# Final stage of an eight-core attention kernel: router products of tiles 1 to 3 ahead of the second half of the first feed-forward tile

## The diff under test

`route` of tile 1 moves ahead of the last tile's variance, `route` of tiles 2 and 3 ahead of the second half of the first tile's `first`. That half leaves PLAN and becomes the first entry of CHUNKS, so every later entry moves back by one place among the rounds: there are 19 instead of 18, in ten groups of two instead of nine. The last group, now behind the tenth and last count round, holds `turn` (3, 1) alone.

```diff
-PLAN = [("route", 0, 0), ("project", 3, 0), ("centre", 3, 0), ("variance", 3, 0), ("first", 0, 0), ("route", 1, 0),
-        ("first", 0, 1), ("route", 2, 0), ("route", 3, 0)]
-CHUNKS = [("second", 0, 0), ("first", 1, 0), ("first", 1, 1), ("turn", 0, 0), ("second", 1, 0), ("turn", 0, 1),
+PLAN = [("route", 0, 0), ("project", 3, 0), ("centre", 3, 0), ("route", 1, 0), ("variance", 3, 0), ("first", 0, 0),
+        ("route", 2, 0), ("route", 3, 0)]
+CHUNKS = [("first", 0, 1), ("second", 0, 0), ("first", 1, 0), ("first", 1, 1), ("turn", 0, 0), ("second", 1, 0), ("turn", 0, 1),
           ("first", 2, 0), ("turn", 1, 0), ("first", 2, 1), ("turn", 1, 1), ("second", 2, 0), ("turn", 2, 0),
           ("first", 3, 0), ("turn", 2, 1), ("first", 3, 1), ("turn", 3, 0), ("second", 3, 0), ("turn", 3, 1)]
```

## The computation

```python
def _L0_ffn_ref(x, attention_mask, wr, br, w1, b1, w2, b2):
    weights = (jnp.einsum('bsd,do->bso', x, wr) + br)[..., 0]
    k = max(1, int(CAPACITY * s)); kk = k - 1
    _, idx = jax.lax.top_k(weights, k)
    sel_idx = idx[:, :kk]
    sel = jnp.take_along_axis(x, sel_idx[:, :, None], axis=1)
    h = jax.nn.gelu(jnp.einsum('bkd,dh->bkh', sel, w1) + b1)
    y = jnp.einsum('bkh,hd->bkd', h, w2) + b2
    w_sel = jnp.take_along_axis(weights, sel_idx, axis=1)
    y = y * w_sel[..., None]
    return jnp.zeros_like(x).at[batch_idx, sel_idx].set(y) + x
...
h = h + _L0_attn_ref(_layernorm(h), ...)
h = h + _L0_ffn_ref(_layernorm(h), ...)
```

## The kernel as it stood

| what (core 0, the slowest, 665.4 us of span; the profiled execution took 667.72 us) | |
|---|---|
| spans of the 8 cores | 658.6 to 665.4 us |
| attention's last work on TensorE ends | about 597 us |
| all router products done | 624.95 us |
| first count summed by TensorE | from 626.03 us |
| second count summed | from 632.44 us |
| granted TensorE clock, 602 to 616 us | 0.50 |
| the same, 618.6 to 625 us | 1.00 |
| the same, 626 to 629.7 us | 0.50 |
| the same, 632.6 to 654.6 us | 1.00 |
| TensorE busy in 640 to 650 us | 9.17 us of 10 |
| first scaling of the chosen tokens | 656.82 us |

### Its profile

The page is one execution under the profiler, slowest core; times in us unless marked ns, Lnnn a source line. Parts: engine busy times, 40 slices in busy tenths (PEclk is TensorE's granted clock), DMA queues, the critical chain, the costliest instruction groups (busy, mean ns, idle before and its releaser), DMA issues. The chain is left out here.

```text
span 665.4 us, 13485 instructions; the slowest of 8 cores (658.6 to 665.4 us)
## 1 busy us (share of the span) xinstructions
PE 585.7 (88%) x5455; PEld 209.0 (31%) x5455; DVE 512.3 (77%) x603; ACT 453.0 (68%) x923; POOL 100.1 (15%) x176
## 2 busy tenths in 40 slices
PE   4999975779898989898999999999999999984992
PEld 1223422324332323232232332233333333332551
DVE  0456668977998999999999999999999743207376
ACT  1356334334786878888888888999889888772361
POOL 8004213124201202020010110010010010013101
PEclk9999896666998999999999999999999989995797
DMA  8900433300200000000000000000000020000001
GB/s 236 325 4 1 93 60 68 65 4 1 51 23 5 2 6 2 5 3 5 1 7 1 2 6 1 2 6 2 1 7 1 2 88 1 2 2 24 0 1 50
DMA packets 11709, 19.48 MB, mean 29 GB/s; under 512 B 2824, under 2 KB 9624, under 8 KB 11520
## 3 DMA queue, kind: packets, MB, share of 16 engines
q1 hardware_dynamic: 11216, 17.90, 10.5%
q10 hardware_dynamic: 432, 0.72, 0.5%
HBM read 14.86 MB, written 3.66 MB: 28 GB/s over the span
## 5 line engine op out<-in xcount | busy, mean ns | idle before, releaser
L1252 ACT ACTIVATE probs<-scores 128x512 f32<-128x512 f32 (+5 forms) x784 | 372.4, 538 | 100.0 <-PE scores L1295 90.7
L451 DVE TENSOR_REDUCE part_max<-max_scores 128x2 f32<-128x1024 f32 (+3 forms) x378 | 393.3, 1103 | 19.5 <-PE max_scores L376 12.1
L1325 PE MATMUL out_acc<-probs,v_keys 128*32 128x256 f32 (+3 forms) x2928 | 226.5, 382 | 0.4 <-POOL probs L1194 0.4
L376 PE MATMUL max_scores<-k_rows,q_rows 64*128 64x512 bf16 (+5 forms) x784 | 149.0, 378 | 26.5 <-DVE part_max L451 24.9
L1295 PE MATMUL scores<-q_rows,k_rows 64*128 64x512 bf16 (+5 forms) x784 | 162.4, 361 | 5.6 <-ACT probs L1252 4.6
L1295 PEld LDWEIGHTS scores<-q_rows,k_rows 64*128 64x128 bf16 (+1 forms) x784 | 55.0, 95 | 106.8 <-ACT probs L1252 85.2
L1325 PEld LDWEIGHTS out_acc<-probs,v_keys 128*32 128x32 f32 x2928 | 58.1, 109 | 95.7 <-issue 64.5
L376 PEld LDWEIGHTS max_scores<-k_rows,q_rows 64*128 64x128 bf16 (+1 forms) x784 | 37.7, 95 | 117.9 <-DVE part_max L451 80.3
L1194 POOL TENSOR_SCALAR_AFFINE_SELECT probs<-probs 128x256 f32<-128x256 f32 (+1 forms) x104 | 41.7, 404 | 170.1 <-ACT probs L1252 170.0
L880 DVE TENSOR_TENSOR gated<-gate,image_then_tokens 128x448 f32<-128x448 f32 x36 | 23.8, 706 | 34.5 <-ACT gate L830 30.6
L1154 POOL CAST max_split<-row_max 128x16 bf16<-128x16 f32 x12 | 2.4, 198 | 256.7 <-DVE row_max L424 256.7
(11 more groups left out here) (171 smaller groups left out, 339.0 us busy)
## 6 DMA issues: line engine op xcount, KB each, us to landing
image_then_tokens<-in_x SPq DMA_DIRECT2D x4, 754.0 KB, 14.6
image_then_tokens<-in_x SPq DMA_DIRECT2D x4, 580.0 KB, 12.9
q_rows<-q_parts_dram SPq DMA_DIRECT2D x36, 56.0 KB
consts<-in_constants SPq DMA_DIRECT2D x1, 1792.0 KB, 20.3
q_parts_dram<-q_st SPq DMA_DIRECT2D x7, 168.0 KB, 2.7
k_rows<-k_parts_dram SPq DMA_DIRECT2D x36, 28.0 KB
rotated_then_sums<-heads_dram SPq DMA_DIRECT2D x7, 112.0 KB
normed_then_heads<-heads_dram SPq DMA_DIRECT2D x7, 112.0 KB
```

The source lines that it names most:

```text
L376: last = nc.tensor.matmul(x.max_scores[to:to + m, n % M_RING, v, 0:keys], x.q_rows[half(v), g, p, q0:q0 + m], x.k_rows[half(v), g, k0:k0 + ...
L451: nc.vector.tensor_reduce(x.part_max[0:m, u % 2, i, :, p, c], x.max_scores[0:m, n % M_RING, :, 0:keys], AX_X, ALU.max).then_inc(x.max_used, 1)
L1252: nc.scalar.activation(probs[0:keys, k % P_RING, s, o:width[t]], scores[0:keys, n % S_RING, o:width[t]], ACT.Exp, scale=float(HD) ** -0.5) ...
L1325: last = nc.tensor.matmul(out_acc[VW * s:VW * s + VW, lo:hi], v_keys[0:keys, g, j, v], probs[0:keys, k % P_RING, s, lo:hi], start=(j == 0 ...
```

## Forecast, written ahead of the run

TensorE was taken to bound the stage from the last tile's variance to the last count round. Gains of 1.0 us (early part) and 0.8 us (last count) summed to 1.8 us: 665.7 us, range 664.6 to 667.1.

## Timing with the edit

About level: a run takes 0.18% less time than it did.

The changed kernel takes 665.84 us (median of 21 runs), against 666.88 us for the kernel before on the same chips (21 runs). The ratio is 0.9982, 95% interval 0.9975 to 0.9989: faster by 1.2 us in 667, and less than the 1.8 us that was forecast.

The account below looks back on a forecast made before the run.

Parts of the forecast that it names:

- Router weights 2.0 us sooner: Final stage, before the counts: only one router tile (1.6 us) stands behind the normalised values, so weights are ready 2.0 us sooner.
- The variance product was pushed back: Last tile's variance: router tile 1 fills a 0.63 us hole ahead of it and delays it by 0.8 to 1.2 us.
- About 1 us of the gain left after three count rounds: Early count rounds: the moved work returns behind the first count, leaving about 1 us of the 2.0 us gain.
- the moved half at up to 2.71 us plus a wait of 0.7 us for its last gelu: Behind the first count: 1.61 us of work returns at the low clock, up to 2.71 us, then waits about 0.7 us.
- time in which TensorE was late for the second count anyway: Before the second count: the returned work falls where TensorE was late anyway, so about 1 us of gain is left.
- An unbroken run might raise the clock sooner: Before 618 us: an unbroken run of matmuls may raise the clock sooner, for up to 0.6 us more gain.
- the hole ahead of tile 3's router products: Before router tile 3: one of two new gaps that could keep the granted clock at 0.50, giving 2 to 3 us back.
- The last transposes, 1.3 us less 0.5: At the last count: no copy of y or last transposes ahead, 1.3 us, less about 0.5 for running later against VectorE.
- The way to the other side: New gaps keep the clock at 0.50 through three or four product groups, giving 2 to 3 us back: 668.3 us.
- all slower outcomes: Whole kernel: chance 0.07 that the change makes it slower.
- the likeliest case: Whole kernel: faster, chance 0.66, with 665.7 us predicted.

## Looking back

### Why the prediction was right in its direction and too large in its size

The forecast was 665.7 us, 1.8 us below the 667.48 us measured before, with a range of 664.6 to 667.1; measured were 665.84 us and a gain of 1.2 us. The closeness of the absolute times is partly luck: the kernel before had a median of 666.88 us over the longer series, and 1.8 us below that would have been 665.1.

**The main cause.** What the change kept is the move of the last transposes from ahead of the last threshold count to behind it, a by-product of the list growing by one entry. With that move alone the kernel took 0.9984 of the time before (0.9970 to 0.9997), the whole change 0.9982 (0.9975 to 0.9989), and the change without that move 0.9995 (0.9982 to 1.0008). These intervals overlap, so the times alone do not settle it; the profiles do. The scaling of the chosen tokens, counted from the centring product and averaged over the cores, began at 44.80 us before, 44.00 in the changed kernel, 43.57 with that move alone (over seven cores, and 43.81 with the eighth, whose clock had risen 5 us late) and 45.26 with the change but without that move. The earlier router products gave their 1.8 us back by the fourth count: the half of the feed-forward products that was moved behind the first count ran at the low clock, a wait behind it kept the clock low in five of eight cores, and in the other three the list that had moved by one entry left 1.1 us of it.

**Router weights 2.0 us sooner: right.** They came 1.7 to 2.0 us sooner in every core. The variance product was pushed back by 0.65 us and not by 0.8 to 1.2, as the router products and the large products overlap a little.

**About 1 us of the gain left after three count rounds: wrong, and this is the step that failed.** At the fourth count the mean over the cores was 25.7 us after the centring product, before and after. Three cores had kept 1.1 us, five were 0.6 to 1.1 us later than the mean before. I had priced the moved half at up to 2.71 us plus a wait of 0.7 us for its last gelu, and they came at 3.3 and 0.72 us; the 2.71 us were read from a row at whose end the clock was already high. I had set them against time in which TensorE was late for the second count anyway; but TensorE is then the bound, and each microsecond of its work moves that count. (Before, VectorE's part of the second count was done at 629.07 us, and TensorE summed it from 632.44.) What I had not priced is what the wait does to the clock. In five cores the granted clock stayed at 0.50 (1.2 GHz) until 20.4 to 21.2 us, in three it rose to 1.00 (2.4 GHz) at 16.2 to 16.5 us. The product of y took 3.26 us in the former and 1.72 us in the latter, and the first scaling came 1.8 us later. With one set of transposes put into that wait, the clock rose by 17.0 us and the first scaling came at 42.8 to 43.0 us in all eight cores, instead of 42.85 in three and 44.6 to 45.0 in five. So the wait is shown to be what delayed the rise; which cores it caught went with the moment of their first rise.

The Trainium skill, page TensorE: Matmul & The Clock Gate, Part 1, says that what watches TensorE's activity runs freely and does not start anew with the kernel, so that the moment at which the clock rises varies from run to run, by about 0.5 us there. The traces agree that the program does not fix the moment, with a larger spread: one program, in one execution, shows second rises 4 us apart in cores that do the same work.

**An unbroken run might raise the clock sooner: wrong.** It rose at 6.0 to 7.6 us after the centring product, against 6.0 to 6.7 before, and it fell sooner, at 9.4 to 11.0 us against 12.8 to 13.5. With the router products of tile 1 put back behind the first half of the feed-forward products, and so no hole ahead of those of tile 3, it still fell at 9.4 to 10.2 us. So the hole ahead of tile 3's router products, which I had named as a danger, is not what made the clock fall; what stood before the fall were router products, now without a large product among them.

**The last transposes, 1.3 us less 0.5: right in size, wrong in its reason.** From the ninth count to the first scaling it was 0.8 us less (6.2 against 5.4 us, core 0). But the 0.5 us were not lost to VectorE: it had its part of the last count ready at 651.6 us, and TensorE was busy with the product of y until 652.2 (core 0). They went between the ninth count and that product, 0.89 us apart instead of 0.45, since the gelu that the product waits for now comes later against that count. With the last transposes moved alone, the same stretch was 1.3 us shorter (4.9 us). With them put back alone, the first scaling came 1.3 us later. That this small by-product is all of the gain that the profiles show is what the forecast did not see.

**The way to the other side.** It was that new gaps keep the clock at 0.50 through three or four groups of products and cost 2 to 3 us (at 2.71 in place of 1.61 us a group, these would be 3.3 to 4.4 us). By the gap ahead of the product of y, that is the mechanism that acted, in five of eight cores; its price was 1.5 us at the second count and 1.8 us at the first scaling, so it took the early gain back and no more. I had given all slower outcomes 0.07, and had spread no part of this price over the likeliest case, although I had read the row of the low clock.

### What to carry to other kernels

When work is moved out of a stretch at the high clock, price it at the clock of the place where it lands, and ask which new wait stands behind it: here a wait of 0.7 us held the clock at 1.2 GHz for about 4 us more in five of eight cores, and filling it with transposes that had to be done anyway gave every core the early rise. With that and with the moved half put where TensorE idled for 1.1 us, the kernel took 0.9951 of the time before. Look at all cores, counted from a common event, since a slowest-core time and one trace show neither the two kinds of cores nor their share.

### What the runs showed of the hardware that was not expected

- The clock fell in the midst of unbroken matmuls. With all 24 router products of tiles 1 to 3 in one run of 4.92 us (2 columns each), the trace, whose matmul ends are modelled, has TensorE busy for 3.20 of 3.20 us, and the clock went from 1.00 to 0.50 inside that run, 3 us after it had begun, with no idle time ahead.
- Transposes in the 0.7 us wait, 1.06 us of them at the low clock, made the clock rise in all eight cores at 16.5 to 17.0 us. The Trainium skill, page TensorE: Matmul & The Clock Gate, Part 4, states that a transpose does not count as busy for the clock as a product does. The measurement, with f32 transposes, differs: the product behind the transposes starts at the same time as without them (16.8 and 16.7 us), and only with them did the clock rise that early in every core. How a transpose counts beside a product was not measured.
- Whether a core was one of the five with the late rise went with where its first rise lay. In two executions with the same order of work up to the second count (the changed kernel, and the same with the last transposes put back), the six cores whose clock had first risen by 6.3 us after the centring product had the early second rise, and the ten with 6.6 us or more the late one. A few tenths of a microsecond in that went with 1.8 us at the first scaling. With the transposes in the wait, two cores with first rises at 6.7 to 6.8 us had the early second rise all the same.
